# A graph attention walk: more source rows kept in DRAM, and the clamp of the scores moved to ScalarE

## What was changed

Slots 0, 2, 4 and 6 of each step are kept instead of 0, 3 and 6, so that 416 pairs instead of 312 are gathered during the fill, stored and loaded back, and 416 instead of 520 are gathered in the walk. VectorE no longer clamps the scores at zero. ScalarE makes relu(-z) in place and then exp(-1 times that), which is exp(min(z, 0)); the two are ordered by a new semaphore.

```diff
--- before.py
+++ after.py
@@ -44,7 +44,7 @@
 RB = 4
 PAIRS = math.ceil((NB + NT - 1) / UN) * UN
 STEPS = PAIRS // UN
-KEPT = (0, 3, 6)
+KEPT = (0, 2, 4, 6)
 LIVE = tuple(u for u in range(UN) if u not in KEPT)
 NKEPT = len(KEPT) * STEPS
 assert NKEPT % UN == 0
@@ -651,8 +651,8 @@
                         act.copy(acc_flat[:, 0:AT], blank[:, 0:1].broadcast_to([P, AT])).then_inc(clear, 1)
 
                 tag, gw, mw = "gat_walk", AW, MW
-                s_oh, s_t, s_ht, s_b, s_z, s_w, s_m, s_a, s_acc, s_c, s_one = (
-                    sem(tag + "_" + n) for n in ("oh", "t", "ht", "b", "z", "w", "m", "a", "acc", "c", "one"))
+                s_oh, s_t, s_ht, s_b, s_z, s_w, s_m, s_a, s_acc, s_c, s_one, s_low = (
+                    sem(tag + "_" + n) for n in ("oh", "t", "ht", "b", "z", "w", "m", "a", "acc", "c", "one", "low"))
                 s_g = [sem(f"{tag}_g{u}") for u in range(UN)]
                 s_ld = [sem(f"{tag}_ld{u}") for u in range(UN)]
                 s_st = [sem(f"{tag}_st{u}") for u in range(UN)]
@@ -722,8 +722,11 @@
                             act.copy(onehot_t[:, u % RB, :, :].rearrange("p j n -> p (j n)"), banks_t[u]).then_inc(s_ht, 1)
 
                         def weights(i, u):
+                            z = zt[:, u % RB, :, 0:4]
                             act.wait_ge(s_z, UN * i + u + 1)
-                            act.activation(msg[:, u % RB, :, D:GW], zt[:, u % RB, :, 0:4], ACT.Exp).then_inc(s_w, 1)
+                            act.activation(z, z, ACT.Relu, scale=-1.0).then_inc(s_low, 1)
+                            act.wait_ge(s_low, UN * i + u + 1)
+                            act.activation(msg[:, u % RB, :, D:GW], z, ACT.Exp, scale=-1.0).then_inc(s_w, 1)
 
                         for u in range(3):
                             copy_onehot(0, u)
@@ -757,15 +760,9 @@
                             dve.tensor_tensor(zt[:, u % RB, :, :], got[:, u, :, D:AW], banks_e[u], ALU.add).then_inc(s_c, 1)
 
                         def score_max(i, u):
-                            dve.wait_ge(s_c, 2 * (UN * i + u) + 1)
+                            dve.wait_ge(s_c, UN * i + u + 1)
                             dve.tensor_tensor(zt[:, u % RB, :, 0:4], zt[:, u % RB, :, 0:4], zt[:, u % RB, :, 4:8],
-                                              ALU.max).then_inc(s_c, 1)
-
-                        def score_clamp(i, u):
-
-                            z = zt[:, u % RB, :, 0:4]
-                            dve.wait_ge(s_c, 2 * (UN * i + u) + 2)
-                            dve.tensor_scalar(z, z, 0.0, None, ALU.min).then_inc(s_z, 1)
+                                              ALU.max).then_inc(s_z, 1)
 
                         def messages(i, u):
                             dve.wait_ge(s_w, UN * i + u + 1)
@@ -789,7 +786,6 @@
                         for u in range(2):
                             score_sum(0, u)
                             score_max(0, u)
-                            score_clamp(0, u)
                         messages(0, 0)
                         dve.wait_ge(clear, 2)
 
@@ -806,8 +802,6 @@
                                 if two:
                                     score_max(*two)
                                 collect(i, u, tile(u))
-                                if two:
-                                    score_clamp(*two)
                                 if not final(i):
                                     make_onehot(i + 1, u)
                         steps(dve, body)
```

## The computation

```python
N, E, H, D = (6250, 100000, 4, 64)          # the real edge list has 200000 edges, dst sorted
feat = (h @ W).reshape(N, H, D)
el = jnp.einsum('nhd,hd->nh', feat, attn_l)
er = jnp.einsum('nhd,hd->nh', feat, attn_r)
e = jax.nn.leaky_relu(el[src] + er[dst], NEG_SLOPE)
emax = jax.ops.segment_max(e, dst, num_segments=N)
ex = jnp.exp(e - emax[dst])
denom = jax.ops.segment_sum(ex, dst, num_segments=N)
alpha = ex / denom[dst]
msg = feat[src] * alpha[..., None]
rst = jax.ops.segment_sum(msg, dst, num_segments=N)
```

## The kernel as it stood

| | us |
|---|---|
| median of 3 runs | 7647.47 (7640.16 to 7653.94) |
| profiled execution | 7632.02, span 7630.3 |
| gathers (L683), first start to last start | 295.4 to 3987.5 |
| matmuls of the fill (L617), first to last | 328.8 to 2053.4 |
| matmuls that add up in the walk (L843), first to last | 2071.3 to 4000.0 |
| busy over the whole span: PE, DVE, ACT, POOL | 5413.9, 3459.2, 1736.6, 2135.8 |

### Profiler output for the unedited kernel

The page is one execution under the profiler, slowest core; times in us unless marked ns, Lnnn a source line. Parts: engine busy times, 40 slices in busy tenths (PEclk is TensorE's granted clock), DMA queues, the critical chain, the costliest instruction groups (busy, mean ns, idle before and its releaser), DMA issues. The chain is left out here.

```text
span 7630.3 us, 130342 instructions
## 1 busy us (share of the span) xinstructions
PE 5413.9 (71%) x37484; PEld 4387.7 (58%) x37485; DVE 3459.2 (45%) x10326; ACT 1736.6 (23%) x4242; POOL 2135.8 (28%) x2057
## 2 busy tenths in 40 slices
PE   2411115665577777777773996999989999549998
PEld 1200003333355555555553895888868888449997
DVE  5411117867666666666667455112151211532222
ACT  0200003667522222222222233000020000133332
POOL 2477770000055555555542120000000000042221
PEclk8655558877688788888885998999999999669999
DMA  3376672222244444444443663444412222436665
GB/s 119 118 212 195 193 203 75 93 92 96 99 115 117 116 116 116 117 118 115 114 109 106 181 180 96 148 163 155 154 68 98 96 93 93 143 120 180 180 183 168
DMA packets 448600, 1001.51 MB, mean 131 GB/s; under 512 B 56758, under 2 KB 314157, under 8 KB 428812
## 3 DMA queue, kind: packets, MB, share of 16 engines
q1 hardware_dynamic: 329116, 650.63, 26.5%
q0 software_dynamic: 112144, 268.88, 13.7%
q10 hardware_dynamic: 7200, 80.28, 2.5%
HBM read 713.64 MB, written 295.09 MB: 132 GB/s over the span
## 5 line engine op out<-in xcount | busy, mean ns | idle before, releaser
L683 POOL DMA_INDIRECT arena<-table,arena x1664 | 1670.3, 1004 | 2034.9 <-DVE arena L772 1604.1
L1277 PE MATMUL banks<-arena 128*128 128x256 bf16 x14700 | 1625.0, 273 | 24.6 <-DMA arena<-counts 24.6
L1277 PEld LDWEIGHTS banks<-arena 128*128 128x128 f16 x14700 | 1440.1, 98 | 205.5 <-DMA arena<-counts 25.4
L617 PE MATMUL banks<-arena 128*128 128x392 bf16 x2368 | 641.1, 425 | 1091.1 <-issue 792.0
L843 PE MATMUL banks<-arena 128*128 128x261 f32 x3328 | 1189.4, 490 | 184.0 <-DVE arena L772 99.0
L617 PEld LDWEIGHTS banks<-arena 128*128 128x128 bf16 x2368 | 341.3, 150 | 1390.4 <-issue 1350.9
L843 PEld LDWEIGHTS banks<-arena 128*128 128x128 f32 x3328 | 698.8, 233 | 299.7 <-DVE arena L772 111.7
L1896 POOL DMA_INDIRECT expert_in<-arena,slot x147 | 146.7, 998 | 2234.4 <-DVEq L1837 2193.3
L1331 DVE TENSOR_TENSOR rings<-rings,banks 128x256 f32<-128x256 f32 x98 | 41.3, 421 | 1346.2 <-PE banks L1269 1346.2
L589 DVE TENSOR_TENSOR arena<-arena 128x1024 bf16<-128x1024 f16 x296 | 204.3, 690 | 959.0 <-remote 397.0
L2112 PEld LDWEIGHTS banks<-yt_ring,arena 128*128 128x128 f32 x5184 | 608.0, 193 | 15.3 <-DVE yt_ring L2001 4.1
(11 more groups left out here) (328 smaller groups left out, 5033.6 us busy)
## 6 DMA issues: line engine op xcount, KB each, us to landing
arena<-counts SPq DMA_DIRECT2D x100, 1568.0 KB, 6.6
arena<-in_L_ffn_W SPq DMA_DIRECT2D x114, 1024.0 KB, 5.1
edge_rows<-arena SPq DMA_DIRECT2D x312, 264.0 KB
arena<-edge_rows SPq DMA_DIRECT2D x312, 264.0 KB
counts<-arena ACTq DMA_DIRECT2D x50, 1568.0 KB, 5.1
arena<-in_L_ffn_w SPq DMA_DIRECT2D x64, 1024.0 KB
expert_in<-arena SPq DMA_DIRECT2D x25, 2028.0 KB, 12.4
arena<-table,arena POOLq DMA_INDIRECT x1664
```

The lines of the kernel that those rows point to most:

```text
L617: last = pe.matmul(psum_all[:, bass.ds(bank, KEYS)], oh_b[:, p // LB % (OR // LB), :, p % LB], oh_k[:, p // KB % (OR // KB), :, p % KB], s ...
L683: pool.indirect_dma_start(out=got[:, u, j, :], out_offset=None, in_=table0, in_offset=bass.IndirectOffsetOnAxis(ap=src_sb[:, 2 * pair + j: ...
L1277: last = pe.matmul(psum[u][:, 0:D], a_ring[:, u, a, :], parts[:, a, k, :], start=(a == 0 and k == 0), stop=(a == NT - 1 and k == 2))
```

## A guess before measuring

The path was taken as the fill, then the attention walk, which cannot start before the fill ends. Fill +245 us and walk -100 us gave +145 us, so 7790 us; range 7670 to 7880.

## Timing with the edit

The kernel now needs 0.96% more time.

The kernel became slower: 7716.77 us (median of 7 runs, 7701.41 to 7728.86) beside 7640.65 us for the kernel before (8 runs), ratio 1.0096, 95% interval 1.0084 to 1.0109. The direction and the range of the forecast held; the forecast step of +145 us was about twice the measured one of +76 us.

The account below looks back on a forecast made before the run.

Parts of the forecast that it names:

- the range of the forecast: Whole kernel: 7670 to 7880 us.
- the forecast step of +145 us: Whole kernel: fill +245 us and walk -100 us, sum +145 us, so 7790 us.
- The direction of the forecast: Whole kernel: slower 0.83, faster 0.12, within 0.2% 0.05.
- The fill: Fill of the attention stage: 208 more gathers prolong it by 266 to 300 us, ending about 245 us later.
- instructions that arrive late behind the gather traffic: Fill: TensorE waits for issue, 508.1 us in 26 waits of about 20 us in a 600 us stretch.
- The walk: Attention walk behind the fill, 832 pairs at 2.33 us: gains 0.12 us a pair, 100 us back.
- Late rows: Walk: part of VectorE's idle time ahead of the sum of the scores, 0.33 us a pair, is for late rows.
- The clamp: Walk: it leaves VectorE, 0.17 us of its record and 0.08 us of its pace.
- The relu: Walk: the scalar engine, waiting most of the time, can carry another 0.21 us.
- The other side of the forecast: Walk: if idle time ahead of the sum vanishes with the clamp's slot, 340 us gained, 7550 us; faster 0.12.

## Looking back

### Why the prediction was right in direction and wrong in size

**Main cause.** The kernel got 1% slower because two changes of the attention stage nearly cancel: the fill ends 260 us later, since 208 gathers more run beside it, and the walk (from its first to its last adding matmul) is only 211 us shorter. With four kept pairs of eight and the clamp left on VectorE the walk is 302 us shorter and the kernel faster than before (ratio 0.992). Moving the clamp on top of that gives 91 us of the walk back by the traces (132 us by the medians of the whole kernel), and with them the sign. It is the order of VectorE's instructions that does this and not the relu: with both edits in and only VectorE's larger-of-two (score_max in the diff) moved behind the collect, the walk takes 1545 us instead of 1718 and the kernel 0.982 of the time before.

The direction of the forecast was partly luck. It held because the clamp's move, which was forecast to help, cost more than the difference between the two stretches; with the gathers as the runs price them and the clamp as it was forecast, the two stretches would have come to 260 - 302 - 67 = -109 us, a faster kernel.

- **The fill: +245 us forecast, +260 measured.** Right: 208 gathers at 1.28 to 1.44 us each prolong a stretch in which the fill all but stands. The reason given, instructions that arrive late behind the gather traffic, was not borne out. With the stores taken away, the traffic of that stretch fell from 199 to 100 GB/s and the fill stood just the same (last matmul at 2320 us). And the profile's "issue" in front of TensorE hid a wait in a ring: its matmuls start 0.33 us behind VectorE's release, VectorE waits for TensorE's signals of two groups back, and those come at least 5.9 us behind the recorded start of a matmul while gathers run, 0.35 us without. It is the gathers themselves; what in them does it was not tried.
- **The walk: 100 us back forecast, 211 measured.** This is the step that failed. It had been reasoned that GpSimd, busy for half of the walk and waiting for VectorE, is no bottleneck, so that fewer gathers give little. The forecast of 0.12 us a pair was the clamp's slot of 0.08 and 0.04 without a source. The runs show that each gather taken out of the walk gives back more than a microsecond: 302 us for 208 of them (1.45 each) with four kept pairs alone, and 531 us for 520 (1.02 each) where only half of each live pair was gathered. The forecast of 100 us fell between a gather term three times its size and a clamp term of the opposite sign. GpSimd's busy share (471 of 900 us) says nothing on this, because it leaves out what gathers do to TensorE's signals: in the kernel before these came on average 0.45 to 0.60 us behind the recorded ends of their matmuls, with half the gathers less than 0.01, and VectorE's busy share rose from 68% to 91% and TensorE's granted clock from 0.83 to 0.98. How much of a gather's price is this lateness was not measured by itself.
- **Late rows as the reason for VectorE's idle time.** Wrong: in the kernel before gathered rows had landed at least 5.3 us ahead of their use and loaded ones at least 10.3. Of the 126 us of idle time in 900, or 0.33 us a pair, about 85 were waiting for late signals of TensorE and about 36 the turn of VectorE's own loop, which no gather touches.
- **The clamp: 0.08 us a pair forecast as its slot.** Of the right sign with three pairs kept, but smaller (the walk 40 us shorter, 0.05 a pair), and of the wrong sign with four (91 us longer). The two edits were added up as if independent. The relu was rightly taken as free: 209 ns on an engine that waits, and with four kept pairs, relu and VectorE's clamp both present the walk was 1590 us, against 1627 without the relu. The Trainium skill, "ScalarE: Activation LUTs", section "Table sets: the hidden batching unit", says that relu stands in every table set; the trace agrees, as the exponential behind the relu waited 0.03 us on average, which leaves no room for a table load.
- **The other side of the forecast, 7550 us.** It took gathered rows to be what VectorE waited for ahead of the sum of the scores; the place was right and the reason wrong. Four kept pairs alone came near it (7585 us), and both edits with the larger-of-two behind the collect went past it (7496 us); there the idle time ahead of the sum was 47.2 us in 483 pairs, 0.10 us each:

```profile
L760 DVE TENSOR_TENSOR small<-arena,banks 128x16 f32<-128x16 f32 x483 | 79.7, 165 | 47.2 <-ACT arena L729 31.8 <-PE banks L826 7.8 <-issue 4.5
```

### What to carry to other kernels

An engine that only issues gathers can cost its neighbours more than its own waits show: before pricing a moved gather by its bottleneck, look for a stretch with and one without gathers and compare the pace of the others, as the fill (eight matmuls every 22.4 us against every 2.5) shows without any run. Two edits that each help are not a sum when both act on a ring of engines that wait for each other; each order of release has to be timed with the other edit in place, and here one instruction's place was worth 173 us of walk (1718 against 1545).

### What the runs showed of the hardware that was not expected

Beside gathers on GpSimd TensorE's work is signalled late. In the fill eight matmuls with their two signals took 22.4 us beside gathers, at one gather every 1.27 to 1.39 us, and 2.5 us without; the signal stood at least 5.9 us behind the recorded start of its matmul against 0.35 us. In the walk TensorE's signals came on average 0.45 to 0.60 us behind the recorded ends of their matmuls, and less than 0.01 us with 520 gathers fewer, which gave 531 us. A low clock alone does not do this: without gathers and at a granted clock of 0.72 to 0.81 (1500 to 2000 us of the kernel before) none of 268 signals was 0.1 us late. VectorE's instructions of the fill took 560 ns with gathers and without, so it is not VectorE's work that is slow. The ends of matmuls in the profile are modelled, so this does not tell a matmul that runs long from a signal that travels late. The Trainium skill, "SBUF — State Buffer", section "Who interferes with whom", states that GpSimd shares a port pair with VectorE alone and that TensorE and ScalarE never wait on anyone. By that rule what gathers cost at these ports could fall on VectorE and never on TensorE. The stretches here show the reverse of it in effect: VectorE's instructions are as fast as before and TensorE's results late. They do not tell whether a port, a queue or the signals are at fault, so what they show is that TensorE is not free of GpSimd's gathers, not by which way they reach it.

TensorE's granted clock went with it: 0.52 in the gather part of the fill, where it mostly waited, 0.94 right behind it in the kernel before and 0.91 in the kernel after, and in the walk 0.83 with all gathers and 0.98 with half. How much of a gather's cost is the wait itself and how much the slower clock behind it was not parted.
